# Mixture-of-experts products of a perceiver layer on Trainium2: selected tokens held stationary, second product on 16 array tiles, weight splitting and start of the schedule rearranged

## The diff under test

- First product: the 32 selected rows are now the stationary operand (128 x 32) and the 64 columns of `f1` stream past them; four slots stand in four column groups of the array. The number of products is the same (256). Their results have the groups on the partitions, so VectorE turns each quarter with a 32 x 32 transpose (128 x 256 elements, eight in all) and adds the bias in a separate operation.
- Second product: pieces of 32 hidden channels in place of 64, on 16 tiles of 32 x 32 of the array, two pieces added up in the accumulator. The number of products doubles, from 128 to 256. The host lays out `f2` and the bias to fit.
- Key and value weights: the upper parts are taken by ScalarE, the rests by GpSimd, none by VectorE.
- TensorE begins with 70 products of a 128 x 128 array of zeros, before the constants have come.
- The order of the operations of every engine in `first_turns`, `turn` and `last_turns`, the waits between them, the places in the accumulator (`ROOM`) and the order of the stores are remade. Apart from the products named above, the operations are the same; below only the end of two of the lists is shown.

```diff
-        inner = [room[:, 2048 + i * 1024:3072 + i * 1024].rearrange("p (j r h g) -> p j r h g", j=4, r=4, h=2) for i in range(2)]
+        inner = [room[:, 2048 + i * 1024:3072 + i * 1024].rearrange("p (q k h g) -> p q k h g", q=4, k=4, h=2) for i in range(2)]
...
+            def key_weights_lower():
+                for c in range(DC):
+                    last = g.tensor_tensor(xk_lo[:, c, :], xk_w[:, c, :], xk_hi[:, c, :].bitcast(F32), ALU.subtract)
+                last.then_inc(S["xk_parts"], 1)
+
+            def value_weights_lower():
+                for c in range(DC):
+                    last = g.tensor_tensor(xv_lo[:, c, :], xv_w[:, c, :], xv_hi[:, c, :].bitcast(F32), ALU.subtract)
+                last.then_inc(S["xv_parts"], 1)
...
             def first_turns():
+                pool.wait_ge(S["xk_upper"], 1)
+                key_weights_lower()
                 pool.wait_ge(S["k_ctx_hi"], 1)
                 ctx_lower()
+                pool.wait_ge(S["xv_upper"], 1)
+                value_weights_lower()
...
+            def key_weights_upper():
+
+                act.wait_ge(S["w_k"], 16)
+                a.copy(xk_hi[:, :, :], xk_w).then_inc(S["xk_upper"], 1)
+
+            def value_weights_upper():
+                a.copy(xv_hi[:, :, :], xv_w).then_inc(S["xv_upper"], 1)
...
             def slots_out_a(j):
-                a.copy(slot_out[0][:, 4 * j:4 * j + 2, :].rearrange("p h d -> p (h d)"), two_banks(f"f2A{j}")[:, 0, :]).then_inc(S["e_cp_a"], 1)
+                r, pair = j % 2, j // 2 * 2
+                a.copy(slot_out[0][:, 4 * r + pair:4 * r + pair + 2, :].rearrange("p h d -> p (h d)"), bank[:, ROOM[f"f2A{pair}"][r], :]).then_inc(S["e_cp_a"], 1)
...
-                dve.wait_ge(S["xv_centred"], 2 + DC)
-                v.tensor_copy(xv_hi[:, :, :], xv_w).then_inc(S["xv_centred"], 1)
-                dve.wait_ge(S["xv_centred"], 3 + DC)
-                v.tensor_tensor(xv_lo[:, :, :], xv_w, xv_hi[:, :, :].bitcast(F32), ALU.subtract).then_inc(S["xv_centred"], 1)
-
-            def key_weights():
-
-                dve.wait_ge(S["w_k"], 16)
-                v.tensor_copy(xk_hi[:, :, :], xk_w).then_inc(S["xk_parts"], 1)
-                dve.wait_ge(S["xk_parts"], 1)
-                v.tensor_tensor(xk_lo[:, :, :], xk_w, xk_hi[:, :, :].bitcast(F32), ALU.subtract).then_inc(S["xk_parts"], 1)
...
-            def inner_biased(part, j):
-                src = one_bank(f"f1{'AB'[part]}{j}")[:, 0:8 * 32].rearrange("p (r h g) -> p r h g", r=4, h=2)
-                bias = fb[:, :].rearrange("p (r j h) -> p r j h", r=4, j=4)[:, :, j, :]
-                v.tensor_tensor(inner[part][:, j, :, :, :], src, bias.unsqueeze(3).broadcast_to([P, 4, 2, 32]), ALU.add).then_inc(S["e_bi"], 1)
+            def inner_turned(part, q):
+                v.transpose(inner[part][:, q, :, :, :].rearrange("p k h g -> p (k h g)"), one_bank(f"f1{'AB'[part]}{q}")[:, 0:4 * FF]).then_inc(S["e_tr"], 1)
+
+            def inner_biased(part, q):
+                it = inner[part][:, q, :, :, :].rearrange("p k h g -> p (k h) g")
+                v.tensor_tensor(it, it, fb[:, 8 * q:8 * q + 8].unsqueeze(2).broadcast_to([P, 8, 32]), ALU.add).then_inc(S["e_bi"], 1)
 
             def slots_out_v(j):
-                v.tensor_copy(slot_out[0][:, 4 * j + 2:4 * j + 4, :].rearrange("p h d -> p (h d)"), two_banks(f"f2A{j}")[:, 1, :]).then_inc(S["e_cp_v"], 1)
+                r, pair = 2 + j % 2, j // 2 * 2
+                v.tensor_copy(slot_out[0][:, 4 * r + pair:4 * r + pair + 2, :].rearrange("p h d -> p (h d)"),
+                              bank[:, ROOM[f"f2A{pair}"][r], :]).then_inc(S["e_cp_v"], 1)
...
+                choice_by_group()
+                dve.wait_ge(S["e_f1_mm"], 5)
+                inner_turned(1, 0)
+                dve.wait_ge(S["e_tr"], 5)
+                inner_biased(1, 0)
+                combined(2)
+                combined(0)
+                combined(1)
+                dve.wait_ge(S["e_f1_mm"], 6)
+                inner_turned(1, 1)
                 dve.wait_ge(S["e_sc_mm"], 4)
                 combined(3)
-                dve.wait_ge(S["s_permT_mm"], 8)
-                choice_by_group()
-                combined(2)
-                dve.wait_ge(S["e_f1_mm"], 5)
-                inner_biased(1, 0)
-                dve.wait_ge(S["e_f1_mm"], 6)
+                dve.wait_ge(S["e_tr"], 6)
                 inner_biased(1, 1)
                 dve.wait_ge(S["e_f1_mm"], 7)
+                inner_turned(1, 2)
+                dve.wait_ge(S["e_tr"], 7)
                 inner_biased(1, 2)
                 dve.wait_ge(S["e_f1_mm"], 8)
+                inner_turned(1, 3)
+                dve.wait_ge(S["e_tr"], 8)
                 inner_biased(1, 3)
                 dve.wait_ge(S["e_f2_mm"], 8)
                 slots_to_rows(1, 0)
+                slots_to_rows(1, 1)
                 slots_to_rows(1, 3)
                 slots_to_rows(1, 2)
-                slots_to_rows(1, 1)
+                dve.wait_ge(S["e_sc_mm"], 5)
+                combined(5)
                 dve.wait_ge(S["e_sc_mm"], 6)
                 combined(4)
-                combined(5)
                 dve.wait_ge(S["e_sc_mm"], 7)
...
-            def expand(part, j):
-
-                dst = one_bank(f"f1{'AB'[part]}{j}")
-                for r in range(4):
-                    for h in range(2):
-                        for c in range(DC):
-                            for a in range(2):
-                                slot, at = 16 * r + 4 * j + 2 * h + a, 16 * r + 4 * j + 2 * a + h
-                                last = mm(dst[a * FF:a * FF + FF, (2 * r + h) * 32:(2 * r + h) * 32 + 32],
-                                          f1_w[:, c, slot * FF:slot * FF + FF], sel_t[part][:, c, at, :],
-                                          start=(c == 0), stop=(c == DC - 1))
+            def expand(part, q):
+
+                dst = one_bank(f"f1{'AB'[part]}{q}")
+                for k in range(4):
+                    for c in range(DC):
+                        for r in range(4):
+                            slot = 16 * k + 4 * r + q
+                            last = mm(dst[32 * r:32 * r + 32, k * FF:k * FF + FF], sel_t[part][:, c, slot, :],
+                                      f1_w[:, c, slot * FF:slot * FF + FF], start=(c == 0), stop=(c == DC - 1))
                 last.then_inc(S["e_f1_mm"], 1)
 
-            def contract(part, j):
-
-                dst = two_banks(f"f2{'AB'[part]}{j}")
+            def contract(part, q):
+
+                rooms = ROOM[f"f2{'AB'[part]}{q // 2 * 2}"]
                 for h in range(2):
                     for r in range(4):
-                        for a in range(2):
-                            last = mm(dst[32 * r:32 * r + 32, a, h * D:h * D + D], inner[part][a * FF:a * FF + FF, j, r, h, :],
-                                      f2_w[a * FF:a * FF + FF, 8 * r + 2 * j + h, :], start=True, stop=True)
+                        for k in range(4):
+                            last = mm(bank[32 * k:32 * k + 32, rooms[r], q % 2 * D:q % 2 * D + D],
+                                      inner[part][32 * r:32 * r + 32, q, k, h, :],
+                                      f2_w[32 * r:32 * r + 32, 8 * q + 2 * k + h, :], start=(h == 0), stop=(h == 1))
                 last.then_inc(S["e_f2_mm"], 1)
...
+                scatter(2)
                 pe.wait_ge(S["s_sel"], 16)
                 expand(1, 0)
                 expand(1, 1)
+                pe.wait_ge(S["e_px"], 6)
+                pe.wait_ge(S["e_tr"], 5)
+                scatter(3)
+                expand(1, 2)
                 pe.wait_ge(S["e_re"], 5)
+                pe.wait_ge(S["e_y"], 3)
                 contract(1, 0)
-                expand(1, 2)
+                pe.wait_ge(S["e_tr"], 6)
+                expand(1, 3)
                 pe.wait_ge(S["e_re"], 6)
                 contract(1, 1)
-                expand(1, 3)
                 pe.wait_ge(S["e_re"], 7)
+                pe.wait_ge(S["e_tr"], 8)
                 contract(1, 2)
                 pe.wait_ge(S["e_re"], 8)
                 contract(1, 3)
-                pe.wait_ge(S["e_px"], 6)
+                pe.wait_ge(S["e_px"], 8)
                 pe.wait_ge(S["e_t"], 8)
                 scatter(5)
                 scatter(4)
-                pe.wait_ge(S["e_px"], 7)
                 scatter(6)
-                pe.wait_ge(S["e_px"], 8)
+                pe.wait_ge(S["e_y"], 6)
                 scatter(7)
 
             def turn(t0, t1, t2, t3, t4):
...
+            pe.wait_ge(S["presets"], 8)
+            for _ in range(70):
+                mm(one_bank("xn_t")[:, 0:P], nm_parts[:, :], nm_parts[:, :], start=True, stop=True)
             pe.wait_ge(S["w_cst"], 16)
             whole_pipeline(first_turns, turn, last_turns)
...
-        "f2": a["L0_ffn_f2"].reshape(SLOTS * FF, D),
-        "fbias": a["L0_ffn_bias"].reshape(SP, P).T,
```

(179 more changed lines are left out.)

1389 lines of the change are left out of this document (620 added, 769 removed), and 18 rows, old and new, of the table ROOM.

## The computation

```python
DM, NE, ES, ESZ = (256, 16, 4, 64)
ne = controller.shape[1]
grouped = x.reshape(x.shape[:-2] + (-1, ne, d))       # 64 groups of 16 tokens
logits = jnp.einsum('...btd,des->...btes', grouped, controller)
tie = jnp.linspace(0.0, 1e-06, ne, dtype=logits.dtype).reshape(ne, 1, 1)
logits = logits + tie
perm = (logits == jnp.max(logits, axis=-3, keepdims=True)).astype(x.dtype)
sel = jnp.einsum('...btd,...btes->...besd', grouped, perm)
inner = jax.nn.relu(jnp.einsum('...besd,desf->...besf', sel, f1) + bias)
...
```

## Where the time went without the edit

| | before |
|---|---|
| median of 3 runs | 320.46 us (319.94 to 321.31) |
| profiled execution, its own time | 320.89 us |
| its span in the trace | 319.0 us |
| TensorE matmul busy | 289.2 us (91%) |
| VectorE busy | 225.8 us (71%) |
| ScalarE busy | 170.1 us (53%) |
| GpSimd busy | 91.7 us (29%) |
| chain that ended last, by engine | TensorE 77%, VectorE 16%, ScalarE 2%, DMA 2%, issue 2% |

### Profiler output for the unedited kernel

One profiled execution on the slowest core, in us unless ns is written; L12 is line 12 of the kernel. 1 busy time (PEld: TensorE's weight loads), 2 busy tenths in 40 slices (PEclk: granted clock), 3 DMA queues, 4 the chain that ended last, 5 costly groups with the idle time before them and its releaser, 6 DMA issues.

```text
span 319.0 us, 10086 instructions
## 1 busy us (share of the span) xinstructions
PE 289.2 (91%) x4423; PEld 233.1 (73%) x4423; DVE 225.8 (71%) x462; ACT 170.1 (53%) x430; POOL 91.7 (29%) x148
## 2 busy tenths in 40 slices
PE   0689999999999999999999999899999978788935
PEld 0568878787887888787888787788788746465825
DVE  2785664875995998499849894997474699963162
ACT  1236467558547763965495659445844664533100
POOL 1424231325214430533062324301411130436000
PEclk9999999999999999999999999999999999999998
DMA  7999501002001100100020000000064000001002
GB/s 210 323 397 372 180 13 58 2 2 69 2 0 32 38 3 2 68 3 2 0 68 2 2 2 0 6 2 0 2 209 125 2 2 3 0 18 51 4 0 70
DMA packets 14332, 18.72 MB, mean 59 GB/s; under 512 B 1105, under 2 KB 13905, under 8 KB 14033
## 3 DMA queue, kind: packets, MB, share of 16 engines
q1 hardware_dynamic: 14288, 18.08, 17.0%
HBM read 17.02 MB, written 1.05 MB: 57 GB/s over the span
## 4 chain that ended last, share of the span: by engine, by line
PE 77%; DVE 16%; ACT 2%; DMA 2%; issue 2%; SPq 1%; POOL 0%; DVEq 0%; ACTq 0%
PE bank L1754 12%; PE bank L1832 8%; PE bank L1817 8%; PE bank L1762 7%; PE bank L1772 5%; PE bank L1748 5%; PE bank L1916 5%; PE bank L1878 4%; PE bank L1867 4%; DVE nmax L1130 4%; DVE sel_room L1231 3%; PE bank L1810 3%; PE bank L1793 3%; PE bank L1938 2%; PE bank L1782 2%; PE bank L1904 2%
## 5 line engine op out<-in xcount | busy, mean ns | idle before, releaser
L1130 DVE TENSOR_REDUCE nmax<-bank 128x4 f32<-128x1024 f32 x32 | 37.7, 1218 | 6.5 <-PE bank L1793 6.3
L370 POOL TENSOR_TENSOR ctx_lo<-f_w,ctx_hi 128x256 fp32r<-128x256 f32 x32 | 23.2, 754 | 57.9 <-ACT ctx_hi L518 57.9
L356 POOL TENSOR_TENSOR rot_s<-raw,cst 128x160 f32<-128x160 f32 x32 | 20.2, 654 | 27.1 <-ACT raw L542 26.9
L494 ACT ACTIVATE probs<-bank 128x1024 f32<-128x1024 f32 x24 | 24.3, 1014 | 5.3 <-PE bank L1817 4.6
L1754 PE MATMUL bank<-qkv_w,hn_t 128*128 128x384 f32 x64 | 23.2, 491 | 0.5 <-ACT hn_t L527 0.5
L383 POOL TENSOR_TENSOR room<-room 128x256 f32<-128x256 f32 x8 | 5.8, 727 | 60.0 <-ACT room L500 46.5
L363 POOL TENSOR_TENSOR q_lo<-room,cst 128x256 fp32r<-128x256 f32 x32 | 18.8, 617 | 10.3 <-DVE room L1115 10.3
L1817 PE MATMUL bank<-q_hi,k_hi 64*128 64x256 f32 x128 | 20.6, 319 | 0.0
L1772 PE MATMUL bank<-xv_hi,ctx_hi 128*128 128x256 f32 x64 | 19.5, 305 | 0.0
L1193 DVE TENSOR_TENSOR q_bd<-bank,cst 128x1024 f32<-128x1024 f32 x16 | 18.9, 1216 | 0.5 <-PE bank L1748 0.5
L1166 DVE TENSOR_TENSOR rot_c<-raw,cst 128x320 f32<-128x320 f32 x16 | 9.9, 627 | 13.0 <-ACT raw L542 12.9
(11 more groups left out here) (161 smaller groups left out, 832.7 us busy)
## 6 DMA issues: line engine op xcount, KB each, us to landing
f_w<-in_ctx_t SPq DMA_DIRECT2D x16, 256.0 KB, 3.0
f_room<-in_f SPq DMA_DIRECT2D x1, 4096.0 KB, 16.0
f_w<-in_f SPq DMA_DIRECT2D x1, 2560.0 KB, 11.2
f_w<-in_f SPq DMA_DIRECT2D x1, 1536.0 KB, 9.1
out<-x_all SPq DMA_DIRECT2D x8, 128.0 KB, 1.9
x_all<-in_x SPq DMA_DIRECT2D x1, 896.0 KB, 9.8
csth<-in_const_h SPq DMA_DIRECT2D x1, 672.0 KB, 7.1
sel_room<-in_lqkv SPq DMA_DIRECT2D x1, 384.0 KB, 6.7
```

What stands on the lines that cost most here:

```text
L356: last = g.tensor_tensor(rot_s[l][:, :, to], src[:, :, fr], sin, ALU.mult)
L370: last = g.tensor_tensor(ctx_lo[:, c, s], ctx_s[:, c, s], ctx_hi[:, c, s].bitcast(F32), ALU.subtract)
L494: a.activation(probs[ROOM[f"probs{i}"]][:, :, :], two_banks(f"scores{i}"), ACT.Exp, scale=HD ** -0.5).then_inc(S[f"c_probs{i}"], 1)
L1130: v.tensor_reduce(nmax[:, 4 * i:4 * i + 4], two_banks(f"max{i}").rearrange("p v (a s) -> p (v a) s", a=2), AX, ALU.max, negate=True).then_ ...
```

## A guess before measuring

The prediction took the kernel as bound by TensorE's instructions from 40 to about 250 us. From 320.5 us it took 3 (start), 2 (end), 1.5 (drain) and about 1 (new order), giving 313.0 us, range 307 to 319.5 us.

## On the chip

Run time stayed within half a per cent, up by 0.39%.

| | before | after |
|---|---|---|
| median of the compared runs | 319.94 us (318.85 to 321.92, 19 runs) | 321.69 us (319.45 to 324.45, 19 runs) |
| ratio, 95% interval | | 1.0039 (1.0022 to 1.0056) |
| profiled execution, its own time | 320.89 us | 323.14 us |
| its span | 319.0 us | 321.3 us |

What follows compares the result with a forecast made beforehand.

Steps and rivals of the forecast that it cites:

- A new order alone can give little: From 40 to about 250 us, TensorE never idle for long: a new order gives little, about 1 us in the sum.
- The start: Start of the kernel: products of zeros bring the fast pace before real work, so key products and others save 3 us.
- The weight parts fit on idle engines: Start of the kernel: ScalarE and GpSimd are mostly idle, so splitting weights fits on them; no separate size given.
- The expert products: End and drain: first product falls from 16 us to about 9, second stays near 8 to 9; 2 and 1.5 us remain.
- The rival: Expert products: records can't pass faster than 31 ns, second's 256 more cost 8 us, about 325 us; chance of slower 0.09.

## Review

### Why the prediction was wrong

The main cause of the measured outcome is the remade order: the lists of operations of all engines with their waits, accumulator places and order of stores, taken together; no run parted them. With everything else equal (zeros, weight parts on ScalarE and GpSimd, old expert products) the kernel in the old order took 2.05 us less than the kernel before and in the new order 1.3 us more, so the order costs 3.3 us. Between the first and the eighth turning of the maxima, an operation that stands once in every turn, it loses 7.9 us (194.0 to 201.9 us), mainly since each steady turn takes 32.0 to 32.1 us in place of 30.8. It gives about 4 us back in the drain (72.2 to 68.1 us), where VectorE is less full: 14.68 us busy from 260 to 280 us in place of 18.91. The start and the end of these two profiles differ by -2.4 and +1.5 us, the start largely because the one in the old order had 3.4 us at the 1.2 GHz level there.

The forecast was 313.0 us, 7.5 us less than before; measured was 1.75 us more, 319.94 to 321.69 us. Of the 9.25 us between them about 4.3 are the order's, 4.0 the expert products' and 1.0 the start's; with either of the first two as forecast, the kernel would have come out faster than before. Step by step:

- **"A new order alone can give little", since TensorE is never idle for long, with 1 us gained for it.** This is the step that failed by most: -1 us was forecast and +3.3 us measured. Its first half was right, and that was the warning: in a turn in which TensorE is idle for 0.01 of 30.8 us, an order has little to gain and much to lose. The sum had a term for what a new order may give and none for what it may take. After the change TensorE is idle for 0.8 us a turn, most of it where it waits for VectorE to finish a tile's choice (1.9 us over three turns, none before). Moving one operation out of VectorE's row halved that wait and put as much in front of the next dependent product (322.7 us); starting the first self attention's projection sooner removed it and shortened the turn only from 32.0 to 31.8 us (321.47 us; at the same mean granted clock 1.2 us less than the changed kernel). The remaining 1.0 us of a turn was not isolated. A piece of it is that the twelve key products, split in two rows, take 3.22 us in place of 2.90; that the rest lies in small waits of the same sort, where one kind of product follows another, is a guess that no run tested.
- **The start, 3 us from the zeros.** Right in mechanism, too large in size. Zeros alone on the kernel before gave 2.0 us (318.04 us), and taking them out of the changed kernel cost 2 to 3 us (323.76 us). Key products began every 0.23 us from 11.8 us on, in place of every 0.41 to 0.43 us until 16.8 us. In the changed kernel's profile most of the gain was lost again, as the granted clock fell to the 1.2 GHz level for 3.4 us at 17.5 us: its first maxima are at 22.5 us, beside 20.3 and 20.4 us in two kernels with the same start and no fall, and 22.9 us without the zeros.
- **The weight parts fit on idle engines.** Right, and worth nothing: 318.18 us with them beside 318.04 us without, each 2.0 us under its kernel before.
- **The expert products, 3.5 us (2 at the end, 1.5 in the drain).** The second step that failed, and nearly as large: they gave nothing. With the old products in the new order the kernel took 321.35 us, +1.3 us, against +1.75 us. The pace was forecast well for the first product (17 to 19 ns a record, 15 ns measured) and somewhat too fast for the second (16 ns, half of 32; 20 to 22 ns measured), and the transpose well too (0.4 us; 0.45 us measured). The profile's drain is 1.8 us shorter with the new products (66.3 beside 68.1 us), but the one with the old products had 3.4 us at the 1.2 GHz level in it; a profile with the new products and such a stretch has 67.6 us. So a gain of 1.5 us there isn't shown. The end gave nothing, for two reasons. The new form needs 512 product records in place of 384 there, each with its weight load. And TensorE is supplied with instructions at 256 in 3.6 to 3.8 us, 28 to 30 ns for a product and its load, so it waited three times (0.58, 1.08 and 0.56 us idle) for the next block. This supply is the cost that the forecast left out. Without the zeros the waits moved by 58 products, to where the instruction count says. At 31 ns a record the old products show no such wait: with them TensorE had no idle time from 293.8 to 306.6 us.
- **The rival, 325 us because records can't pass faster than 31 ns.** Records did pass at 15 ns, so it was wrong as put; but over a long row of them the supply of instructions sets nearly that pace.

The Trainium skill ("TensorE: Matmul & The Clock Gate", Wait — 56ns, not 53.3ns?) states that the start-to-start time of matmuls never drops below about 25 ns. In this trace 128 products of 128x32 weights and 64 columns took 1.96 us, 15 ns each, so the measurement decides; by that page's figure alone the first product would have saved 512 times 6 ns, 3 us by estimate, in place of 8.

In differences of medians the steps from the kernel before to the changed one are zeros -2.0, weight parts 0, order +3.3, new products +0.5 (within noise), together +1.8 us. Each step is the difference of two neighbouring kernels, so the sum is no test of them.

The sum had no term for the clock either. The changed kernel's ten runs with a mean granted clock of 0.989 have a median of 321.27 us and the eight with 0.979 to 0.984 one of 322.8 us, while none of 59 runs in the old order had less than 0.988. With the old products, the zeros and the moved weight parts, runs at the same mean clock, 0.989, stand at 318.54 us in the old order and 321.18 us in the new one, 2.6 us apart; so about 0.7 of the order's 3.3 us may come through the clock.

### What to carry to other kernels

When one engine is busy without a gap in a steady turn, a schedule remade for other reasons has little to gain there and can lose: price the turn after the change. The old order for the loop and the new one for the drain would be the next kernel to try; no run here did. Smaller, faster products are worth their pace only while instructions arrive: count the instructions of the stretch, not the array time alone. And where an operation is moved out of a full in-order list, look for the wait at the next product that depends on that list before counting the gain.

### What the runs showed of the hardware

- TensorE was supplied with instructions at 256 in 3.56 to 3.83 us in a dense row. A row of products at 15 to 22 ns each ran until a block was used up and then stood for 0.56 to 1.19 us, with "issue" in the bracket; the places moved with the number of instructions ahead.
- At the start, products ran at half pace until 16.8 us while the granted clock of the windows read 1.00. 70 products of zeros, of 128 columns, from 1.98 us on brought the fast pace before the first real product at 9.6 us.
- The granted clock fell to the 1.2 GHz level for 3.4 us in the middle of work: at 17.5 us in the changed kernel, at 11.2 us in two kernels that also had the zeros, at 277 us in two kernels in the new order, and at none of these places in the other profiles. Around the four last transposes, with TensorE idle for 4.8 to 5.0 us, it fell for 3.4 or 6.8 us in every profile, and the last 128 products took 5.2 to 6.6 us.
